# Third weight tile by seven quarter products, and its LoRA factors spread by transfers

**Profiler page.** One profiled execution on the slowest core, in us unless ns is written; L12 is line 12 of the kernel. 1 busy time (PEld: TensorE's weight loads), 2 busy tenths in 40 slices (PEclk: granted clock), 3 DMA queues, 4 the chain that ended last, 5 costly groups with the idle time before them and its releaser, 6 DMA issues.

```text
span 224.6 us, 2914 instructions
## 1 busy us (share of the span) xinstructions
PE 220.1 (98%) x1090; PEld 186.3 (83%) x1090; DVE 156.1 (70%) x227; ACT 107.6 (48%) x161; POOL 45.6 (20%) x46
## 2 busy tenths in 40 slices
PE   8999899999999999999999999999999999999995
PEld 7889888888878888888888888888888888888884
DVE  3976987999897878787878654766261479407673
ACT  5771776879463727273745353664311525204000
POOL 3287777300000000000000060001995000000000
PEclk9999999999999999999999999999999999999999
DMA  6978455980002011020200073481621200005716
GB/s 206 395 211 249 142 171 165 264 215 11 0 3 70 23 24 72 8 85 0 93 4 0 0 227 79 133 307 52 208 99 27 89 0 0 3 0 200 267 58 225
DMA packets 9277, 24.64 MB, mean 110 GB/s; under 512 B 1520, under 2 KB 2416, under 8 KB 9136
## 3 DMA queue, kind: packets, MB, share of 16 engines
q1 hardware_dynamic: 7216, 18.36, 24.3%
q0 software_dynamic: 1616, 5.83, 9.4%
q10 hardware_dynamic: 432, 0.27, 0.4%
HBM read 22.36 MB, written 2.10 MB: 109 GB/s over the span
## 4 chain that ended last, share of the span: by engine, by line
PE 87%; DMA 5%; POOL 2%; SPq 2%; ACT 2%; issue 1%; DVE 1%; ACTq 0%
PE gate_ps L1144 19%; PE up_ps L1144 15%; PE up_ps L1216 12%; PE gate_ps L1216 12%; PE gate_ps L1075 4%; PE up_ps L1075 4%; PE td_ps L1144 3%; DMA x_raw<-in_x_t 2%; PE td_ps L1101 2%; PE td_ps L1099 2%; DMA b_raw<-in_b_early,rows 2%; PE gate_ps L1152 2%; POOL b_raw L391 2%; PE up_ps L1152 2%; SPq L301 1%; PE gate_ps L1266 1%
## 5 line engine op out<-in xcount | busy, mean ns | idle before, releaser
L391 POOL DMA_INDIRECT wl_raw<-in_b_dn,rows x4 | 3.9, 967 | 89.8 <-PE up_ps L1152 88.9
L696 DVE SCALAR_TENSOR_TENSOR b_stack<-b_hi,lo_rows,b_raw 96x1024 fp32r<-96x1024 f32 x11 | 14.0, 1275 | 3.4 <-ACT b_hi L460 3.3
L460 ACT CAST b_hi<-b_raw 96x1024 fp32r<-96x1024 f32 x11 | 11.5, 1048 | 6.8 <-DMA b_raw<-in_b_early,rows 5.4
L574 ACT CAST act_hi<-silu 128x512 fp32r<-128x512 f32 x7 | 4.3, 620 | 19.8 <-DVE silu L849 19.8
L743 DVE TENSOR_TENSOR wd_lo<-wd_raw,wd_hi 128x1280 fp32r<-128x1280 f32 x4 | 6.5, 1637 | 8.3 <-ACT wd_hi L494 8.3
L1216 PE MATMUL up_ps<-act_hi,wd_hi 128*128 128x512 f32 x40 | 9.8, 392 | 0.0
L1216 PE MATMUL gate_ps<-act_hi,wd_hi 128*128 128x512 f32 x40 | 9.8, 390 | 0.0
L1216 PE MATMUL up_ps<-act_lo,wd_hi 128*128 128x512 f32 x40 | 9.7, 389 | 0.0
L1216 PE MATMUL gate_ps<-act_lo,wd_hi 128*128 128x512 f32 x40 | 9.7, 389 | 0.0
L391 POOL DMA_INDIRECT ad_raw<-in_a_dn,ids x8 | 8.8, 1103 | 2.4 <-issue 2.4
L673 DVE TENSOR_TENSOR q_lo<-q_raw,q_hi 128x768 fp32r<-128x768 f32 x7 | 6.7, 956 | 3.3 <-ACT q_hi L444 3.3
(11 more groups left out here) (324 smaller groups left out, 646.9 us busy)
## 6 DMA issues: line engine op xcount, KB each, us to landing
q_raw<-in_w_sum SPq DMA_DIRECT2D x7, 512.0 KB, 3.3
wd_raw<-in_w_dn SPq DMA_DIRECT2D x4, 640.0 KB, 3.8
x_raw<-in_x_t SPq DMA_DIRECT2D x8, 256.0 KB, 4.3
zs_in<-in_zs SPq DMA_DIRECT2D x4, 512.0 KB, 5.3
res<-in_x_t SPq DMA_DIRECT2D x8, 256.0 KB, 5.0
out_y<-res SPq DMA_DIRECT2D x7, 256.0 KB, 2.4
w_raw<-in_w_gu SPq DMA_DIRECT2D x3, 512.0 KB, 6.1
wq_int<-in_wq SPq DMA_DIRECT2D x1, 1024.0 KB, 4.8
```

Of the source, the lines that this page charges most:

```text
L391: nc.gpsimd.indirect_dma_start(out=dst, out_offset=None, in_=table, in_offset=bass.IndirectOffsetOnAxis(ap=at_row, axis=0)).then_inc(lande ...
L460: nc.scalar.copy(b_hi[0:KL], b_raw[0:KL, :, j, :]).then_inc(b_hied, 1)
L696: nc.vector.scalar_tensor_tensor(out=b_stack[0:KL, :, j, :], in0=b_hi[0:KL].bitcast(F32), scalar=lo_rows[0:KL, 0:1], in1=b_raw[0:KL, :, j, :],
```

**Old kernel.**

| | before |
|---|---|
| median of 3 runs | 226.2 us (226.02 to 226.7) |
| the profiled execution, its own time | 226.36 us |
| its span in the profile | 224.6 us |
| TensorE matmul busy | 220.1 us, 98% of the span, 1090 instructions |
| VectorE busy | 156.1 us, 70%, 227 instructions |
| ScalarE busy | 107.6 us, 48%, 161 instructions |
| GpSimd busy | 45.6 us, 20%, 46 instructions |
| moved by the DMA engines | 24.64 MB, mean 110 GB/s |
| granted TensorE clock | full (1.0) over the whole span |

**Computes.**

```python
# x: 8 sequences x 128 tokens x 512; idx: one adapter of 16 per sequence; rank 16
gate = x @ W_gate.T + 0.5 * (x @ A_gate[idx].T) @ B_gate[idx].T     # 512 -> 1376
up   = x @ W_up.T   + 0.5 * (x @ A_up[idx].T)   @ B_up[idx].T
act  = silu(gate) * up
down = act @ W_down.T + 0.5 * (act @ A_down[idx].T) @ B_down[idx].T  # 1376 -> 512
w    = (weight_q - zero_point) * scale                               # int4 groups of 128
out  = x + down @ w.T + bias
```

**Change tried.**

- `SUMS` goes from 4 to 3: tile 3 is made by `sum_tile` too, and units 6 and 7 are gone. The quarter sums of x and tile 3's weight quarters are made earlier in both engines' lists.
- B of tiles 3 to 10 is gathered once in compact form (128 rows), split in high and low there in two parts (`late_part`), and 24 transfers within SBUF copy the parts to the three row groups of each pair, in place of a copy and a fused multiply-add over 96 rows for every tile.
- In each sum tile the adapter of the up part for the second half of the tokens is a product of its own in a bank (`start=True`), added once by VectorE, in place of one matmul pair with t and one with -t: 8 adapter matmuls of 256 columns per tile in place of 10.
- The matmuls of the down adapter (`project_act`) for units 0 to 5 move from the plain units into tile 3. The split of A_down moves on VectorE into the loop over sum tiles.
- The high part of the first weight slice is made by VectorE in place of ScalarE.

The diff, cut to its core:

```diff
@@ -24,17 +24,18 @@
 SHORT = 1
 LONG = [j for j in range(FT) if j != SHORT]
 UNITS = 2 * FT
-SUMS = 4
+SUMS = 3
 PLAIN = 2 * SUMS
 SUM_TILES = FT - SUMS
 KL = 3 * Q
 EARLY = 3
-MID = 6
+LATE = FT - EARLY
+SPREADS = 3 * PAIRS
 LORA_SCALE = 0.5
...
@@ -77,15 +78,18 @@
         b_stack = at("b_stack", "act", [P, PAIRS, FT, 2 * P], F32R)
 
 
-
         early = FT * row
         under = [early + p * FT * PT * 4 + 2 * PT * 4 for p in range(PAIRS)]
-        b_hi = at("b_hi", "act", [P, PAIRS, FT, 2 * P], F32R, early)[:, :, FM, :]
+        b_hi = at("b_hi", "adown", [P, PAIRS, 2 * P], F32R, 2 * KT * P * 4)
         sh_hi = [at(f"sh_hi{h}", "act", [P, 2, KT, 2, P], F32R, under[h]) for h in range(2)]
         sh_lo = [at("sh_lo0", "temps", [P, 2, KT, 2, P], F32R), at("sh_lo1", "act", [P, 2, KT, 2, P], F32R, under[2])]
         t_val = [at(f"t_val{h}", "act", [P, 2, HALF], F32, under[h]) for h in range(2)]
-        ad_raw = at("ad_raw", "act", [P, NB, FT, R], F32, under[3])
-        small = under[3] + NB * FT * R * 4
+        ad_raw = at("ad_raw", "act", [P, NB, FT, R], F32, under[3] + PT * 4)
+
+        late_raw = at("late_raw", "act", [P, LATE, 2 * P], F32, EARLY * PT * 4)
+        late_hi = at("late_hi", "act", [P, LATE, 2 * P], F32R, under[0] + PT * 4)
+        late_lo = at("late_lo", "act", [P, LATE, 2 * P], F32R, under[2] + PT * 4)
+        small = under[3] + PT * 4 + NB * FT * R * 4
         idx_all = at("idx_all", "act", [P, PAIRS + 1 + NB], I32, small)
         ids_f = at("ids_f", "act", [P, NB], F32, small + 64)
...
@@ -322,15 +338,26 @@
             sp.wait_ge(a_landed, 16)
             load_w(2)
             sp.wait_ge(w_loed, w_count(0))
-            sp.wait_ge(b_landed[1], PAIRS * 16)
-            load_w(3)
+            sp.wait_ge(late_landed, 16)
+            load_sum_w(3)
             sp.wait_ge(sh_loed, 2)
             sp.wait_ge(ad_landed, NB * 16)
             load_sum_w(4)
-            for j in range(5, 7):
-                sp.wait_ge(w_loed, w_count(j - 3))
-                load_sum_w(j)
-            for j in range(7, FT):
+            def spread(n):
+
+                tiles = slice(EARLY + of_late(n).start, EARLY + of_late(n).stop)
+                sp.wait_ge(late_loed, n + 1)
+                for p in (2, 3, 0, 1):
+                    for i, part in enumerate((late_hi, late_hi, late_lo)):
+                        sp.dma_start(b_stack[i * Q:(i + 1) * Q, p, tiles, :].bitcast(F32),
+                                     part[p * Q:(p + 1) * Q, of_late(n), :].bitcast(F32)
+                                     ).then_inc(late_spread[n], 16)
+
+            sp.wait_ge(w_loed, w_count(2))
+            load_sum_w(5)
+            spread(0)
+            spread(1)
+            for j in range(6, FT):
                 sp.wait_ge(p3_done, j - 3 - SUMS + 1)
                 load_sum_w(j)
             sp.wait_ge(p3_done, SUM_TILES - 1)
...
@@ -397,16 +424,11 @@
             pool.wait_ge(x_landed[2 * KT - 1], 16)
             for p in range(PAIRS):
                 gather(b_raw[0:KL, p, 0:EARLY, :].rearrange("p j m -> p (j m)"), b_early, rows[0:KL, p:p + 1],
-                       b_landed[0])
-            for p in range(PAIRS):
-                gather(b_raw[0:KL, p, EARLY:MID, :].rearrange("p j m -> p (j m)"), b_mid, rows[0:KL, p:p + 1],
-                       b_landed[1])
+                       b_landed)
+            gather(late_raw[:, :, :].rearrange("p j m -> p (j m)"), b_late, rows[:, PAIRS:PAIRS + 1], late_landed)
             pool.wait_ge(ids_made, 2)
             for b in range(NB):
                 gather(ad_raw[:, b, :, :].rearrange("p j r -> p (j r)"), a_dn, ids[:, b:b + 1], ad_landed)
-            for p in range(PAIRS):
-                gather(b_raw[0:KL, p, MID:FT, :].rearrange("p j m -> p (j m)"), b_late, rows[0:KL, p:p + 1],
-                       b_landed[2])
...
             def b_part(j):
-                act.wait_ge(b_landed[(j >= EARLY) + (j >= MID)], PAIRS * 16)
+                act.wait_ge(b_landed, PAIRS * 16)
                 if j:
                     act.wait_ge(b_stacked, j)
                 nc.scalar.copy(b_hi[0:KL], b_raw[0:KL, :, j, :]).then_inc(b_hied, 1)
+
+            def late_part(n):
+                act.wait_ge(late_landed, 16)
+                act.wait_ge(ts_loed, 1)
+                nc.scalar.copy(late_hi[:, of_late(n), :], late_raw[:, of_late(n), :]).then_inc(late_hied, 1)
...
@@ -499,14 +524,16 @@
             nc.scalar.activation(zeros[0:1, P:P + 1], zeros[0:1, 0:1], ACT.Silu)
             for k in range(KT):
                 x_part(0, k)
-                act.wait_ge(first_landed[k], 16)
-                nc.scalar.copy(w_hi[0][:, k, :, :], w_raw[0][:, k, :, :]).then_inc(w_hied, 1)
+                if k:
+                    act.wait_ge(first_landed[k], 16)
+                    nc.scalar.copy(w_hi[0][:, k, :, :], w_raw[0][:, k, :, :]).then_inc(w_hied, 1)
             for k in range(KT):
                 x_part(1, k)
             for h in range(2):
                 short_part(h)
             for i in range(2):
                 a_part(i)
+            x_sum(1, 1)
             b_part(0)
             b_part(1)
             t_part(0)
@@ -514,45 +541,36 @@
             silu_part(0)
             silu_part(1)
             act_part(0)
+            late_part(0)
             act_part(1)
             t_part(1)
             b_part(2)
-
-            for u in range(2, PLAIN):
-                silu_part(u)
-                if u == 2:
-                    b_part(3)
-                if u == 3:
-                    w_part(3)
-                if u == 4:
-                    b_part(4)
-                if u == 5:
-                    quarters(SUMS)
-                if u == 6:
-                    sums(SUMS)
-                    b_part(5)
-                act_part(u)
-                if u == 3:
-                    act.wait_ge(ad_landed, NB * 16)
-                    for h in range(2):
-                        nc.scalar.copy(ad_st[:, h, :, 0, :, :], of_half(ad_raw, h)).then_inc(ad_hied, 1)
-                if u == 4:
-                    act.wait_ge(ts_loed, 2)
-                    nc.scalar.activation(t_neg[0:KL, :], t_stack[0:KL, 1, HALF:NT].bitcast(F32), ACT.Copy, scale=-1.0
-                                         ).then_inc(t_negated, 1)
-                if u == 5:
-                    x_sum(2, 3)
-                    x_sum(1, 3)
-                if u == 6:
-                    x_sum(3, 3)
-                    x_sum(4, 4)
+            late_part(1)
+
+            x_sum(2, 3)
+            silu_part(2)
+            act_part(2)
+            silu_part(3)
+            quarters(SUMS)
+            act_part(3)
+            silu_part(4)
+            sums(SUMS)
+            act_part(4)
+            silu_part(5)
+            x_sum(3, 3)
+            x_sum(4, 4)
+            act.wait_ge(ad_landed, NB * 16)
+            act.wait_ge(b_stacked, EARLY)
+            for h in range(2):
+                nc.scalar.copy(ad_st[:, h, :, 0, :, :], of_half(ad_raw, h)).then_inc(ad_hied, 1)
+            act_part(5)
 
             def first_sum(j):
...
@@ -766,9 +788,14 @@
                 dve.wait_ge(ids_made, 1)
                 nc.vector.tensor_copy(ids[:, :], ids_f[:, :]).then_inc(ids_made, 1)
 
+            dve.wait_ge(first_landed[0], 16)
+            nc.vector.tensor_copy(w_hi[0][:, 0, :, :], w_raw[0][:, 0, :, :]).then_inc(w0_hied, 1)
             for k in range(KT):
                 x_part(0, k)
-                dve.wait_ge(w_hied, k + 1)
+                if k:
+                    dve.wait_ge(w_hied, k)
+                else:
+                    dve.wait_ge(w0_hied, 1)
                 nc.vector.tensor_tensor(w_lo[0][:, k, :, :], w_raw[0][:, k, :, :], w_hi[0][:, k, :, :].bitcast(F32),
                                         SUB).then_inc(w_loed, 1)
...
@@ -784,77 +811,72 @@
             b11, b12, b21, b22 = x_sum_raw[1], x_sum_raw[3], x_sum_raw[4], x_sum_raw[2]
             nc.vector.tensor_tensor(b11, b12, b11, SUB).then_inc(xs_made, 1)
             nc.vector.tensor_tensor(b12, b22, b12, SUB).then_inc(xs_made, 1)
+            dve.wait_ge(xs_made, 1)
+            nc.vector.tensor_tensor(b22, b22, b11, SUB).then_inc(xs_made, 1)
             b_part(0)
             dve.wait_ge(mask_made, 4)
             t_part(0)
             b_part(1)
+            dve.wait_ge(xs_made, 3)
+            nc.vector.tensor_tensor(b21, b21, b22, SUB).then_inc(xs_made, 1)
             up_part(0)
             w_part(2)
             up_part(1)
             t_part(1)
+            late_part(0)
             b_part(2)
             act_part(0)
             act_part(1)
-
-            for u in range(2, PLAIN):
-                up_part(u)
-                if u == 2:
-                    b_part(3)
-                if u == 3:
-                    w_part(3)
-                if u == 4:
-                    b_part(4)
-                if u == 5:
-                    quarters(SUMS)
-                if u == 6:
-                    sums(SUMS)
```

(145 more changed lines are left out.)

11 lines of the change are left out of this document (removed).

**After the run.** Run time went up by 1.8%.

The changed kernel takes 230.44 us (median of 5 runs, 229.72 to 230.93) against 226.34 us (226.02 to 226.7) before on the same chip: a ratio of 1.0179, 95% interval 1.0151 to 1.0207. It is 4.1 us slower. The profiled execution is the quickest of the five, 229.72 us with a span of 228.0 us, 3.4 us over the span before.

A forecast was written before the change was run, and what follows sets the result against it. The prediction took TensorE to set the time: 226.2 us before, less 3.0 us of matmuls taken away, plus 4.2 us of stalls in tile 3, gives 227.4 us, range 225.0 to 229.0.

The forecast's parts named there:

- slower being likeliest: Whole kernel: chance 0.55 of slower by over 0.3%, 0.18 of within 0.3%, 0.27 of faster by over 0.3%.
- the sum: Whole kernel: 226.2 us before, less 3.0 us of matmuls, plus 4.2 us of stalls, gives 227.4 us.
- TensorE sets the time, so matmuls taken away count in full: Whole kernel: TensorE hardly waits, so 13 full matmuls fewer at 0.23 us each save 3.0 us, unless other engines come late.
- TensorE reaches tile 3 near 44.1 us: Entry of tile 3: TensorE arrives 34 full matmuls after unit 2's gate, near 44.1 us in place of near 58.
- The copy of the first product ends near 50 to 52 us: Tile 3: ScalarE's copy of the first product, behind other listed work, ends near 50 to 52 us; wanted near 47.
- The walk along both engines' lists: VectorE and ScalarE up to tile 3: operations timed one by one; low sums end near 47.7 us, unit 5's product near 49.
- TensorE's stall at the new sum tile: Tile 3: TensorE stalls about 0.7 us before the second product and 3 to 4 us before the third.
- some 4.2 us together: Tile 3: the two stalls of TensorE cost some 4.2 us in all, entered in full in the forecast.
- The transfers of B should land in time; the later tiles only lose work on VectorE: Tile 3 and after: B's transfers should arrive in time and later tiles only lose VectorE work; no cost was added.
- never won back: After tile 3: the some 4.2 us that TensorE stalls there are not recovered later.

The follow-up runs named there:

- the stall at 2.5 us: The changed kernel with ScalarE's two copies of A_down moved from ahead of unit 5's copy to behind the third silu: 228.48 us, ratio 1.0085 to the kernel before.

**Why the prediction was wrong, and where it was right.**

The main cause: ScalarE copies the first product of the new sum tile out of its bank only after five other operations of its list (two x sums, two copies of A_down, one copy of the plain part), and TensorE stands still for 3.9 us (4.06 us from start to start) until that copy ends; behind this idle time its clock is half for about 3.4 us, which costs 1.65 us more. The two, with a second wait of 0.78 us, outweigh the 3.3 us of matmuls taken away. With the copy and A_down's copies moved ahead, and nothing else changed, the kernel took 227.0 us in place of 230.4 us, 0.9 us over the kernel before in place of 4.1.

- The forecast was 227.4 us, from 225.0 to 229.0, slower being likeliest. The measured time is 230.4 us: the direction was right, and the range missed it. The change costs 4.1 us over the kernel before, where the sum had 1.2 us.
- "TensorE sets the time, so matmuls taken away count in full": right. 13 full matmuls were priced at 3.0 us. Six at 0.228 us (a pair starts every 0.45 to 0.46 us) gave 1.37 us, and the 14 short ones 0.28 us a tile over seven tiles (11.77 to 11.49 us), 1.96 us; together 3.3 us.
- "TensorE reaches tile 3 near 44.1 us": it did at 43.92 us. "The copy of the first product ends near 50 to 52 us": it ended at 51.85 us. The walk along both engines' lists, operation by operation, held to within 0.3 us: the low parts of the weight sums were ready at 47.86 us (forecast 47.7), the product for the last plain unit at 49.28 us (forecast 49).
- TensorE's stall at the new sum tile was put at 0.7 us and 3 to 4 us, 4.2 us in all. It measured 0.78 and 4.06 us, 4.8 in all: 0.6 us short.
- The step that failed is "some 4.2 us together", taken as the whole price of the stall. The granted clock, 1.00 throughout before, fell to 0.50 at the end of TensorE's idle time and came back near 55.4 us; 18 matmuls took 5.81 us in place of 4.16. With 16 unneeded matmuls put in the idle time the clock stayed full and the kernel took 228.7 us. That is 1.65 us which the sum had no term for. The Trainium skill, "TensorE: Matmul & The Clock Gate", Terms, puts the penalty at the throttled time times the share of the clock that is lost. By that rule, and with about 3.4 us at 0.50 in the trace of the changed kernel, the estimate is 1.7 us; the trace agrees, with 1.65 us.
- The terms as measured give 3.15 us at TensorE's end (-3.33 + 0.78 + 4.06 + 1.64, the last being the mean over two runs at full clock), and the last matmul ended 3.3 us later than before (225.13 against 221.84 us). The profiled executions differ by 3.4 us. The medians differ by 4.1 us; the other executions had spans up to 229.2 us, and where those lose up to 1.2 us more was not seen. It is no second fall of the clock, since the three with the longer spans had the same mean of 0.993 as the profiled one. So of the 2.9 us by which the sum fell short, 1.6 us is the clock and 0.6 us the stall; the saving was 0.3 us larger than priced, and about 0.9 us stays unexplained.
- "The transfers of B should land in time; the later tiles only lose work on VectorE": right for the change as it stands, with no DMA busy during the stall. But the second half of B's split fills VectorE's list in the new sum tile, and the stall hid that. With the stall at 2.5 us and with none TensorE's last matmul ended at the same time, 221.85 and 221.84 us, both at full clock up to there; with none there was a new wait of 0.6 us in the next tile. So "never won back" was too simple: of the last 2.5 us of the stall nothing came back at TensorE's end until VectorE's list was cleared as well, and then 1.4 us. With that half of the split moved one tile later, and the load of the next weights ahead of the transfers, the kernel took 225.8 us beside 226.0 us before.

What stays open: in that last kernel TensorE's final matmul ends 1.4 us earlier than before, yet the time is the same within 0.2%. Its span ended 2.9 us after the last VectorE operation, against 2.3 us in the trace of before. Over all eight traces this end lies between 2.3 and 3.0 us, and it was 2.4 and 3.0 us for two kernels on the same chip, so a single trace of each kernel can't tell whether the change has a part in it. Open too is why the times of the kernel with nine matmuls put in its stall of 2.5 us spread over 3.5 us, though its clock was nearly full in all ten executions.

**What to carry to other kernels.**

Where a stage is brought forward, walk every engine's list up to the first thing that TensorE needs of it: the small copy that frees or passes on a bank belongs ahead of the bulk work for later, and here one such place was worth about 3.2 us (0.9 us over the kernel before in place of 4.1), nearly as much as the change had taken away. Then look at the next engine's list: a stall can hide that another engine is full. Price a stall of TensorE with the matmuls behind it at half the clock as well, once it is as long as the 3.9 us seen here; with a stall of 2.5 us the mean clock was 0.992 in seven executions of ten. A row of small transfers also fills the list of the engine that issues them, so put the load that the next tile needs ahead of it.

**What the runs showed of the hardware.**

- The clock needed no long idle time: one hole of 3.9 us in a kernel whose TensorE was busy for 96% of the span halved it for about 3.4 us. It did not fall behind holes of 0.6 us in any trace.
- Behind a hole of 2.5 us the clock seems to fall in some executions and to stay full in others. The one with a trace ran at 1.00 throughout, but the mean granted clock of the span was 0.992 in seven of that kernel's ten executions, close to the 0.993 of the trace with 3.4 us at half clock. With nine matmuls put in the hole it was 0.996 or more in all ten. The kernel before had 0.992 too, in three of its 53 executions beside the experiments (228.4 to 228.9 us), so a single execution proves little: read the clock of each.
- A 128 KB transfer from SBUF to SBUF takes SyncE about 0.63 us to issue (12 of them from 70.73 to 78.28 us). The Trainium skill, "DMA: Bandwidth & Descriptors", "Anatomy of one DMA — SWDGE (gpsimd) path", says that DMA engines don't wait on semaphores and that any such wait happens on the issuing sequencer before dispatch. The trace agrees: SyncE issued the first of the 12 at 70.73 us, when the VectorE operation that they need had ended at 70.70 us, and the load behind them in its list only at 78.28 us; put ahead of them, the same load was issued at 59.47 us.
- A wait costs more than its idle time: the 0.60 us wait moved the next matmul by 0.78 us, the 3.90 us wait by 4.06 us, as matmuls otherwise start before the one ahead has ended (a matmul of 512 columns is recorded as 0.40 us long, and the next starts 0.23 us after it).
